# Running sums of head 0: scores in four row groups, a tile's score chunks in one batch

## The diff under test

The rows of q and k of head 0 (partitions 0 to 7) are copied by 24 DMAs, of 8 partitions by 512 columns each, to partitions 32 to 39, 64 to 71 and 96 to 103 of two further buffers. Chunk 0 of a tile's scores reads the first row group, chunks 1, 2 and 3 the other three; the first chunk past column 512 waits for all 24 copies. TensorE's order is now: all score chunks of tile t + 2, then all sum chunks of tile t. ScalarE follows the same order. The new buffers lie where the rows of the last tiles' sums are written later.

```diff
--- before.py
+++ after.py
@@ -600,6 +600,11 @@
                 e.dma_start(bias[:, 256:384], a["L0_attn_a_b_attn"][256:384].unsqueeze(0).to_broadcast([128, 128])).then_inc(d_w, 16)
                 e.dma_start(WG, a["w_projT"]).then_inc(d_late, 16)
                 e.dma_start(XB, a["L0_attn_a_b_proj"].unsqueeze(0).to_broadcast([128, 128])).then_inc(d_late, 16)
+                for c in range(4):
+                    for ready, of, to in ((3 * c + 1, q_t, q_rows), (3 * c + 3, k_t, k_rows)):
+                        w.wait_ge(qkv_biased, ready)
+                        for g in range(1, 4):
+                            e.dma_start(cols(to, c)[32 * g:32 * g + 8, :], cols(of, c)[0:8, :]).then_inc(d_rows, 16)
                 rpe_sync(e, w)
                 for i in range(3):
                     w.wait_ge(part, 2 * i + 1)
@@ -715,13 +720,17 @@
             pieces_of = {t: [n for n, x in enumerate(chunks) if x[0] == t] for t in range(NT + 2)}
             order = [("score", n) for t in (0, 1) for n in pieces_of[t]]
             for t in range(NT):
-                more = [("score", n) for n in pieces_of[t + 2]]
-                while len(more) > len(pieces_of[t]):
-                    order.append(more.pop(0))
-                for n in pieces_of[t]:
-                    if more:
-                        order.append(more.pop(0))
-                    order.append(("sum", n))
+                order += [("score", n) for n in pieces_of[t + 2]] + [("sum", n) for n in pieces_of[t]]
+
+
+
+            q_rows, k_rows = reg(D0 + 13312, 2048), reg(D0 + 15360, 2048)
+            d_rows = sem("f_d_rows")
+
+            def head_rows(g):
+
+                rows = slice(32 * g, 32 * g + 8)
+                return (q_t[rows], k_t[rows]) if g == 0 else (q_rows[rows], k_rows[rows])
 
             def sums_tensor(e, w):
                 for kind, n in order:
@@ -730,7 +739,11 @@
                         w.wait_ge(qkv_biased, 3 * (t // 4) + 3)
                         if n >= 4:
                             w.wait_ge(f_relu, n - 3)
-                        e.matmul(bank(n % 4, c1 - c0), q_t[0:8, 128 * t:128 * t + 128], k_t[0:8, c0:c1], start=True, stop=True).then_inc(f_scores, 1)
+                        g = c0 // 512
+                        if g:
+                            w.wait_ge(d_rows, 384)
+                        q, k = head_rows(g)
+                        e.matmul(bank(n % 4, c1 - c0), q[:, 128 * t:128 * t + 128], k[:, c0:c1], start=True, stop=True).then_inc(f_scores, 1)
                     else:
                         w.wait_ge(f_masked, 2 * t + 2)
                         i = c0 // 512
```

## What the kernel has to compute

```python
att = jnp.einsum('bhid,bhjd->bhij', q, k) / jnp.sqrt(jnp.float32(hd))    # hd = 8, T = 2048
att = jnp.where(causal[None, None], att, neg_inf)
S = jax.nn.relu(att[:, 0])                      # head 0 alone
S = S.at[..., 0].set(0.0)
S = S * (1.0 - jnp.eye(T, dtype=S.dtype))
S_shifted = jnp.concatenate([jnp.zeros((B, 1, T), S.dtype), S[:, :-1]], axis=1)
FF = jnp.cumsum(S_shifted, axis=1)              # the running sums
att = att - FF[:, None]
...
keep = rank < eff_k[None, :, None]              # rank of FF in its row: a search follows the sums
...
```

## Where the time went without the edit

| | |
|---|---|
| median of 3 runs | 2983.0 us |
| lowest, highest | 2960.94, 2986.77 us |
| span of the profiled execution | 2972.6 us |
| TensorE (PE) busy | 2648.6 us, 89% |
| VectorE (DVE) busy | 1845.0 us, 62% |
| ScalarE (ACT) busy | 1787.0 us, 60% |
| GpSimd (POOL) busy | 337.1 us, 11% |
| first and last start of a score product (L733) | 26.1, 125.7 us |
| last start of a sum's product (L746) | 140.1 us |

### Its profile

One profiled execution on the slowest core, in us unless ns is written; L12 is line 12 of the kernel. 1 busy time (PEld: TensorE's weight loads), 2 busy tenths in 40 slices (PEclk: granted clock), 3 DMA queues, 4 the chain that ended last, 5 costly groups with the idle time before them and its releaser, 6 DMA issues. The chain is left out here.

```text
span 2972.6 us, 75835 instructions
## 1 busy us (share of the span) xinstructions
PE 2648.6 (89%) x31084; PEld 1645.1 (55%) x31084; DVE 1845.0 (62%) x5185; ACT 1787.0 (60%) x3488; POOL 337.1 (11%) x710
## 2 busy tenths in 40 slices
PE   8998978888888799999998889999999999897596
PEld 3386955666666563222212456676676667655355
DVE  5599978778787574100001657777777787753862
ACT  2375856555566527999998227666666666532331
POOL 1100033222222010000000100000000000016016
PEclk8998979999999899999999899999999999898598
DMA  3140001001110202110000010000000000203103
GB/s 95 42 67 1 2 2 17 17 17 17 17 17 10 54 1 66 54 45 1 1 1 1 17 40 2 7 7 7 2 7 7 7 2 2 79 29 47 33 13 59
DMA packets 84736, 67.84 MB, mean 23 GB/s; under 512 B 40584, under 2 KB 73496, under 8 KB 84008
## 3 DMA queue, kind: packets, MB, share of 16 engines
q1 hardware_dynamic: 75944, 56.70, 8.0%
q0 software_dynamic: 8448, 6.30, 1.6%
HBM read 47.21 MB, written 19.96 MB: 23 GB/s over the span
## 5 line engine op out<-in xcount | busy, mean ns | idle before, releaser
L1733 ACT ACTIVATE arena<-ps 128x1024 f32<-128x1024 f32 x512 | 474.1, 1300 | 25.9 <-PE ps L1683 24.1
L1184 DVE CUSTOM_DVE_ANT_0 arena<-ps,arena 128x1024 f32<-128x1024 f32 (+7 forms) x384 | 349.7, 930 | 107.8 <-PE ps L1060 91.9
L2111 DVE CUSTOM_DVE_ANT_0 arena<-ps,arena 128x512 f32<-128x512 f32 (+3 forms) x640 | 371.2, 643 | 26.7 <-PE ps L1975 25.9
L1136 ACT ACTIVATE arena<-ps 128x1024 f32<-128x1024 f32 (+3 forms) x320 | 275.4, 895 | 133.4 <-PE ps L1093 129.9
L2068 ACT ACTIVATE arena<-arena 128x1152 f32<-128x1152 f32 (+15 forms) x256 | 306.4, 1199 | 63.4 <-DVE arena L2111 63.4
L1975 PE MATMUL ps<-arena 64*128 64x512 f32 (+3 forms) x1280 | 270.4, 547 | 3.5 <-ACT arena L2044 1.1
L1694 PE MATMUL ps<-arena 128*32 128x512 f32 x2048 | 273.0, 604 | 0.0
L2006 PE MATMUL ps<-arena 128*64 128x128 f32 x4352 | 262.3, 275 | 0.0
L2006 PEld LDWEIGHTS ps<-arena 128*64 128x64 f32 x4352 | 235.3, 137 | 33.4 <-issue 28.7
L887 PE MATMUL ps<-arena 128*128 128x256 bf16 (+1 forms) x2176 | 238.4, 273 | 14.7 <-DVE arena L859 9.3
L1088 PE MATMUL ps<-arena 64*128 64x64 f32 x4352 | 218.0, 232 | 19.4 <-ACT arena L1136 11.5
(11 more groups left out here) (298 smaller groups left out, 4095.0 us busy)
## 6 DMA issues: line engine op xcount, KB each, us to landing
arena<-scr_q SPq DMA_DIRECT2D x256, 32.0 KB
scr_s<-scr_f SPq DMA_DIRECT2D x1, 4096.0 KB, 17.7
arena<-scr_k SPq DMA_DIRECT2D x32, 128.0 KB
arena<-by_head_k SPq DMA_DIRECT2D x16, 192.0 KB
arena<-scr_s SPq DMA_DIRECT2D x16, 192.0 KB, 2.6
arena<-by_head_q SPq DMA_DIRECT2D x28, 96.0 KB
by_head_k<-arena SPq DMA_DIRECT2D x5, 512.0 KB, 4.5
scr_x<-arena SPq DMA_DIRECT2D x2, 1024.0 KB, 5.4
```

What stands on the lines that cost most here:

```text
L1136: e.activation(turned_block(u, kc), src, ACT.Exp, scale=-1.0).then_inc(exped, 1)
L1184: e.tensor_tensor_reduce(scored_block(u, g)[:, lo:hi], PS[:, 1024 * (k % 2):1024 * (k % 2) + hi - lo], NF[t][:, lo:hi], -1.0, mxs[:, col - ...
L1733: e.activation(PTR[k % RS], PS[:, at(n):at(n) + 1024], ACT.Sigmoid, scale=float(1 / np.sqrt(8.0))).then_inc(weighed, 1)
L2111: e.tensor_tensor_reduce(slot(u, t, g)[:, lo:hi], PS[:, base(step) + 512 * g:base(step) + 512 * g + hi - lo], bias, -1.0, mxs[:, col - 1:c ...
```

## Expected

TensorE was taken as the bound; scores side by side save 18 us, perhaps 20 with the low clock, less up to 2 us for copies and 1 us for VectorE: net 17 to 18, from 2983 to 2965 us, range 2946 to 2984.

## On the chip

| | before | after |
|---|---|---|
| median | 2979.69 us (4 runs) | 2941.31 us (4 runs) |
| lowest, highest | 2960.94, 2986.77 us | 2937.11, 2942.43 us |
| span of the profiled execution | 2972.6 us | 2939.4 us |
| first start of a score product | 26.1 us | 26.7 us |
| last start of a sum's product | 140.5 us | 107.2 us |

The two profiled executions differ by 33.2 us, and the last three lines of the table put all of it into the stage of the running sums; behind it nothing changed. (The last start is that of the last product's second record, 140.5 us; its weight load starts at 140.1 us.)

A forecast was written before the change was run, and what follows sets the result against it.

The forecast's parts named there:

- TensorE bounds the stage: In the running sums, TensorE was taken as busy throughout, with VectorE at 9.60 and ScalarE at 7.85 of 20 us.
- Scores side by side, 18 us at the full clock: In the running sums, score chunks in four row groups: 33.6 us become 14.3, about 1 us more for batches.
- The sums keep their two products at 0.98 us: In the running sums, each chunk's two sum products stay, about 0.98 us each of the chunk's 2.96 us.
- The low clock stays and only scales the work: From 45 to 65 us the clock is 0.56 and work dearer, so the 18 us saved become perhaps 20.
- the strongest way to more than 1% faster: The running sums' low-clock stretch, costing about 9 us, shrinks as TensorE does less: 2950 us; over 1% faster given 0.18.
- The wait for the copies, up to 2 us: The first chunk past column 512 waits for 24 small copies, giving back up to 2 us.
- VectorE holding TensorE up, 1 us: In two-chunk tiles VectorE's work is nearly as long as the tile's period; TensorE may wait once or twice, 1 us.

## Review

### Why the prediction was wrong

The prediction said 2965 us, from 2983, within 2946 to 2984; the changed kernel took 2941.31 us, ratio 0.9886 (0.9851 to 0.9921). The profiled executions lie 33.2 us apart, all of it in the stage of the running sums, whose length from the first score product to the last sum product fell from 114.4 to 80.5 us. It divides into three parts, by the trace's clock and by a kernel with the new order alone (a tile's score chunks in one batch, all in one row group), whose stage takes 92.3 us at the full clock:

| part | us |
|---|---|
| low clock: 30.7 us at the lower level before, 3.4 after, half of each | -13.7 |
| fewer changes between products of 8 and of 128 rows: 99.1 to 92.3 us at full clock | -6.8 |
| scores side by side, less the 2.5 us wait for the copies: 92.3 to 78.8 us | -13.5 |
| sum (the parts are rounded): 114.4 to 80.5 us | -33.9 |

The prediction had the third part and not the first two: it allowed about 2 us for the low clock and nothing for the changes of row count, and together they are 20.5 us, more than the scores side by side. That is the main cause of the miss, and neither of the two alone would have carried 2965 us out of the range (2953 and 2958 us). The start has a share too: 2983 us less 33.9 is 2949 us, inside the range, and 2983 us was the median of three runs of a kernel whose median over 26 later runs was 2969.53 us.

**TensorE bounds the stage: right.** It was busy all through the stage before, and when only its own products got cheaper (the kernel before with its scores over all 128 rows, in the same order) the stage fell to 87.6 us and the kernel to 2945.16 us.

**Scores side by side, 18 us at the full clock: the mechanism was right, the size near.** A batch of four chunks takes 1.07 us, as a like form in a later stage had shown (1.14 to 1.31 us). With the 2.5 us wait added back, the row groups are worth 16.0 us. The Trainium skill, TensorE: Matmul & The Clock Gate, Part 3 (packing small matmuls), gives 3.07 times for four row tiles of a 512-column product; here four of 512 columns took 1.07 us against 0.86 us for one behind its like, so they ran 4 x 0.86 / 1.07 = 3.2 times as fast, and the trace agrees.

**The sums keep their two products at 0.98 us: this step failed.** Not all of the 0.98 us was the product. Between products of equal row count one takes 0.86 us, or 2.58 us for the three of a chunk; the rest of the chunk's 2.96 us is weight loads that aren't hidden where the number of rows changes, 0.19 us for each of two changes. The stage of the kernel before has 63 changes, that of the changed kernel 27: 6.8 us of gain that the prediction doesn't have. It is shown by taking the change of rows away: with 128-row scores the old and the new order give the same stage (87.6 and 87.4 us); with 64-row scores, at the full clock throughout, the stage is 99.7 us, as long as the kernel before would be at that clock (99.1 us). The trace of the kernel before already had it, at the end of the stage, where no scores stand between the sum products (0.86 us from start to start):

```profile
137.50 1.02 PE L745 MATMUL ps<-arena 128*128 128x512 f32 x2
138.36 1.02 PE L746 MATMUL ps<-arena 128*128 128x512 f32 x2
139.22 1.02 PE L745 MATMUL ps<-arena 128*128 128x512 f32 x2
```

**The low clock stays and only scales the work: this step failed, and it is the larger of the two terms that the sum lacked.** The prediction took the window at 0.56 (45 to 65 us) as given and made 18 us into "perhaps 20"; the stretch went nearly whole, 13.7 us. It named a shrinking stretch as the strongest way to more than 1% faster, but sized it from one window (9 us), when the two windows behind it, at 0.93 and 0.75, held another 6.4 us; and the 2950 us that it gave doesn't follow from its own figures, as 2965 less 9 is 2956. Its reason, that TensorE would do less, isn't what the runs show. What they show is the number of rows of the scores: over 8 rows the clock was at the lower level for 30.7 us of the stage, over 64 rows, in the same order and with the same time from start to start, for none of it, and over 128 rows for none of it either, each in one profiled execution. The changed kernel still has 8-row products, but four of them fill the time of one, so that they take some 15 us of its stage (7424 columns at 1.05 us for 512), where they took some 35 us at the full clock before (17408 columns). TensorE was busy for 20.00 of 20 us in the stretch where the clock fell, so it wasn't idleness. The Trainium skill, TensorE: Matmul & The Clock Gate, Part 1, has the clock follow how busy the engine has been. Here an engine that the profile calls fully busy lost it, and the rows in use decided; the measurement goes before the page's wording.

**Neither half of the change does this alone.** The new order without row groups gave 0.9978 (0.9949 to 1.0006) with 27.3 us at the lower clock; row groups in the old order gave 0.9991 (0.9967 to 1.0015). Side by side, and with it most of the gain, needs both.

**The wait for the copies, up to 2 us: 2.5 us, too small by little.** Each of the 24 copies holds SyncE's queue for 624 ns, which wasn't priced. But it isn't a free gain either: with the copies awaited two tiles later the wait was gone and the kernel took 2941.59 us, the same, as the clock stood low for 6.8 us and not 3.4.

**VectorE holding TensorE up, 1 us: not seen.** In the changed kernel TensorE waits once in the stage, the 2.5 us for the copies; no sum product waits for VectorE's additions.

What stays open: how the clock's fall depends on how the 8-row products are spread. In batches in one row group it fell six times and was low for 27.3 us; in the old order with row groups it was low for 10.2 us; and with the copies awaited later it fell at 28.6 us, at the start of the stage, where the kernel before had 1.00. Nor does one profile stand for every run: the kernel before ranged from 2957 to 2997 us in 26 runs, and the kernels with 128-row scores from 2943 to 2952. The mean granted clock of whole runs goes with it (the slowest of the 26, 2996.59 us, had 0.941, the four fastest, up to 2957.99 us, had 0.953 to 0.955), but in which part of a run it was low is known only for the one traced execution of each kernel. By those 26 runs (median 2969.53 us) the gain is 28 us and not 38. As the two parts at the full clock make 20.3 us, an estimate is that a usual run of the kernel before loses some 8 us more to the clock than the changed kernel, and not 13.7.

### What to carry to other kernels

Where a product over few rows stands between products over 128 rows, TensorE can pay more than its column count: here 0.19 us at each change of row count, and half its clock in stretches where the profile called it fully busy. So before such a change is costed, look at the granted clock of the whole stage, not of one window, and compare the start-to-start time of like products with and without a neighbour of another row count. Collect the few-row products into batches over different row groups: here that took away most of the clock's cost (15.4 to 1.7 us) and over half of the changes (63 to 27) and ran the products side by side, while order or row groups alone gave nothing that could be measured in the total.

### What the runs showed of the hardware

- The granted clock fell to 0.50 with TensorE busy all through, where a third of its work was products over 8 rows (30.7 us of 114.4); with 64 or 128 rows in their place it never fell in the stage.
- From its start to the next start, an f32 product of 512 columns over 128 rows took 0.86 us between its likes, 0.96 us behind one of 8 or 64 rows and 0.95 us ahead of one; the 8- or 64-row product between two of 128 rows took 1.05 us. That is 0.19 us for each change of row count, and 12 us for the 63 of the stage (99.7 us with 64-row scores against 87.6 with 128-row ones).
- A copy from 8 partitions to 8 others (16 KB) held SyncE's queue for 624 ns, and 24 of them took 16.2 us of it.
